# Moving the norm of the MLP's last eight input chunks from GpSimd to VectorE

## The diff under test

The norm of chunks 8 to 15 goes to VectorE, as the last work of step n for chunk n+3, with a semaphore of its own (`ht_late`) for the transpose to wait on. GpSimd keeps chunks 0 to 7, and its dispatches of the first five images follow one another.

```diff
                     def turn_h(n):
-                        w(pe, "ht_ready", n + 1)
+                        if n < AHEAD:
+                            w(pe, "ht_ready", n + 1)
+                        else:
+                            w(pe, "ht_late", n - AHEAD + 1)
                         w(pe, "h_low", n)
...
                         for j in range(BT):
                             for k in range(2):
                                 dispatch(pool, b, j, k)
-                            m = AHEAD + 2 * b + j // CT
-                            if m < CHUNKS:
-                                norm(m, j % CT)
...
+                    def norm(m):
+                        w(dve, "ht_turned", m - 1)
+                        for j in range(CT):
+                            t = m * CT + j
+                            ins = dve.tensor_scalar(ht[m % 2][:, j, :], res[:, t, :], sc_c2[:, t:t + 1], sc_d2[:, t:t + 1], ALU.mult, ALU.add)
+                        ins.then_inc(S["ht_late"], 1)
...
                         if n in route_of:
                             top(route_of[n])
+                        if n + 3 in range(AHEAD, CHUNKS):
+                            norm(n + 3)
...
-                    w(dve, "ht_ready", CHUNKS)
+                    w(dve, "ht_ready", AHEAD)
+                    w(dve, "ht_late", CHUNKS - AHEAD)
```

More of the change, by code:

```diff
@@ L1286, in conv_attn_moe @@
             S = {name: sem("m_" + name, ph) for name in
-                 ("ht_ready", "ht_turned", "h_full", "h_low", "up", "gelu", "down", "t1", "stats", "fold", "hx_ready",
+                 ("ht_ready", "ht_late", "ht_turned", "h_full", "h_low", "up", "gelu", "down", "t1", "stats", "fold", "hx_ready",
                   "names", "x_turned", "hc_ready", "logit", "top", "chosen", "ranked", "spot", "placed_", "counted", "chain",
@@ L1292, in conv_attn_moe @@
             STEP0, STEPS = -3, CHUNKS + 3
+            AHEAD = 8
             raw2 = res[:, 0:22, :].rearrange("p k c -> p (k c)")[:, 0:EXPERTS * HID].rearrange("p (e h) -> p e h", h=HID)
@@ L1556, in weights_low @@
                         pool.tensor_tensor(low, WHOLES[g % len(WHOLES)], dst.bitcast(F32), ALU.subtract).then_inc(S["w_low"], 1)
-                    AHEAD = 8
                     def norm(m, j):
```

## The computation

```python
# attention block, second half
h2 = layer_norm(x, norm2_g, norm2_b)
m = gelu(h2 @ W1.T + b1, approximate=False) @ W2.T + b2     # 128 -> 512 -> 128
t = t + x + m
# mixture of experts: top 2 of 8 experts for each token
logits = ln(t).reshape(-1, C) @ router_w.T
topk_probs, topk_idx = top_k(softmax(logits), 2)
...
h = silu(flat @ w1[e].T) * (flat @ w3[e].T); y = h @ w2[e].T
out = sum over the two experts of gate * y
```

## Where the time went without the edit

| | before |
|---|---|
| median of 3 runs | 1044.8 us (1044.72 to 1047.84) |
| profiled execution, its own time | 1044.63 us |
| span of its trace | 1042.8 us |
| mean granted TensorE clock | 0.888 |
| busy over the span: PE, DVE, ACT, POOL | 807.7, 624.5, 427.6, 490.3 us |
| busy from 472 to 572 us: PE, DVE, ACT, POOL | 81.40, 44.24, 38.88, 77.97 us |

### Profiler output for the unedited kernel

One profiled execution on the slowest core, in us unless ns is written; L12 is line 12 of the kernel. 1 busy time (PEld: TensorE's weight loads), 2 busy tenths in 40 slices (PEclk: granted clock), 3 DMA queues, 4 the chain that ended last, 5 costly groups with the idle time before them and its releaser, 6 DMA issues. The chain is left out here.

```text
span 1042.8 us, 20217 instructions
## 1 busy us (share of the span) xinstructions
PE 807.7 (77%) x5351; PEld 678.9 (65%) x5351; DVE 624.5 (60%) x2116; ACT 427.6 (41%) x1152; POOL 490.3 (47%) x566
## 2 busy tenths in 40 slices
PE   2698888568988895898887664887787999999900
PEld 1233333368878895787766454777777999999800
DVE  3489898666776675165353363443344767677748
ACT  2232422256566662665252342222222444444324
POOL 0010110057778886627777501455555444444425
PEclk9899999788999998799697875888889999999955
DMA  5101000210000000011111101322222222222159
GB/s 138 39 22 41 20 0 1 74 34 2 1 1 2 2 1 1 1 55 39 44 39 45 42 1 26 90 70 60 57 60 62 63 69 66 64 68 66 49 176 312
DMA packets 59894, 52.26 MB, mean 50 GB/s; under 512 B 9532, under 2 KB 53140, under 8 KB 59796
## 3 DMA queue, kind: packets, MB, share of 16 engines
q1 hardware_dynamic: 40640, 29.14, 10.2%
q0 software_dynamic: 8448, 17.45, 4.9%
q10 hardware_dynamic: 10708, 4.47, 1.6%
HBM read 28.34 MB, written 22.69 MB: 49 GB/s over the span
## 5 line engine op out<-in xcount | busy, mean ns | idle before, releaser
L1806 POOL DMA_INDIRECT mixed<-yt,sidx x136 | 130.4, 959 | 157.5 <-ACT yt L1902 107.5
L1244 POOL DMA_INDIRECT xs<-hx,didx x128 | 124.9, 976 | 104.7 <-POOLq L1335 45.5
L1866 PE MATMUL bank<-w2T,hmt 128*128 (+1 forms) x816 | 119.3, 284 | 0.0
L1902 ACT ACTIVATE yt<-bank 128x128 f32<-128x128 f32 x136 | 37.9, 278 | 177.2 <-PE bank L1866 134.3
L1915 DVE TENSOR_TENSOR hm<-bank,sl 128x342 f32<-128x342 f32 x136 | 69.9, 514 | 67.5 <-ACT sl L1891 36.7
L597 DVE TENSOR_TENSOR res<-bank,norm 128x512 f32<-128x512 f32 x144 | 95.1, 685 | 24.6 <-PE bank L427 22.8
L1866 PEld LDWEIGHTS bank<-w2T,hmt 128*128 128x128 f32 (+1 forms) x816 | 107.1, 200 | 0.5 <-issue 0.2
L496 POOL TENSOR_TENSOR redu<-redu_full,redu 32x512 fp32r<-32x512 f32 x16 | 20.2, 1275 | 146.8 <-ACT redu L470 146.8
L1857 PE MATMUL bank<-cst,hm 128*128 128x128 f32 (+1 forms) x408 | 70.5, 283 | 18.5 <-DVE hmt L1921 15.8
L1909 DVE TENSOR_TENSOR xl<-bank,xh 128x128 fp32r<-128x128 f32 x136 | 39.3, 289 | 70.5 <-ACT xh L1886 54.6
L1891 ACT ACTIVATE sl<-bank 128x342 f32<-128x342 f32 x136 | 62.4, 459 | 33.7 <-PE bank L1851 15.5
(11 more groups left out here) (302 smaller groups left out, 2104.7 us busy)
## 6 DMA issues: line engine op xcount, KB each, us to landing
xg<-xs SPq DMA_DIRECT2D x136, 65.0 KB
y<-mixed SPq DMA_DIRECT2D x16, 512.0 KB, 5.0
stage<-in_x SPq DMA_DIRECT2D x8, 512.0 KB, 4.2
out<-tok ACTq DMA_DIRECT2D x16, 256.0 KB, 4.9
mixed<-yt,sidx POOLq DMA_INDIRECT x136
xs<-hx,didx POOLq DMA_INDIRECT x128
res<-in_L_ffn_w SPq DMA_DIRECT2D x1, 1364.0 KB, 6.4
raw<-in_L_ffn_w SPq DMA_DIRECT2D x8, 128.0 KB
```

Of the source, the lines that this page charges most:

```text
L1244: pool.indirect_dma_start(xs, bass.IndirectOffsetOnAxis(didx[b % NX][:, j, k:k + 1], 0), hx[b % NX][:, j, :], None).then_inc(dispatched[b ...
L1806: pool.indirect_dma_start(mixed, bass.IndirectOffsetOnAxis(sidx[n % RY][:, :], 0), yt[n % RY][:, :], None).then_inc(scattered[n % RY], 16)
L1866: ins = pe.matmul(yb[n % 2][:, 0:P], hmt[n % 2][0:m, k, :], w2T[0:m, c], start=(k == 0), stop=(k == len(HT) - 1))
```

## A guess before measuring

No engine is full between 472 and 572 us; TensorE, working in order, stops for late operands. The direct gain of 3.9 us gives 1040.9 us, and one microsecond for the clock is counted: 1040 us, range 1028 to 1046.

## On the chip

The edit cost 1.6% of the run time.

The change makes the kernel slower: 1062.1 us as the median of 8 runs, against 1045.0 us before. The ratio is 1.0164 (95% interval 1.0149 to 1.0180), a loss of 17 us. The profiled execution after took 1064.2 us.

The account below looks back on a forecast made before the run.

Parts of the forecast that it names:

- GpSimd's norm is late for four transposes, 3.9 us: TensorE's transposes of chunks 8, 9, 12 and 13 wait 1.04, 1.13, 0.82 and 0.92 us; removing this gains 3.9 us.
- The norms fit into VectorE's idle time: Eight chunks' norms, estimated 1.4 us each and 11 us together, fit VectorE's idle time between routing and next residual.
- each chunk is ready within 0.2 us of when TensorE wants it: With VectorE norming, each chunk is ready within 0.2 us of when TensorE wants it.
- The dispatches become closer together, but nobody waits for them: GpSimd's dispatches become closer together, but nobody waits for them before the experts start.
- One microsecond of the gain was counted for a higher clock: Fewer TensorE gaps might return up to some 5 us in each of two slow stretches; only one microsecond is counted.
- the long wait belongs to ScalarE and the change doesn't touch it: TensorE's 3.76 us wait for ScalarE, after which transposes take 1.11 instead of 0.66 us, is untouched by the change.
- The strongest way to a slower kernel: VectorE's 11 us of norms, ahead of the residual, all land on the path, less 3.9 us: 1052 us; slower chance 0.11.

## Review

### Why the prediction was wrong

The prediction was 1040 us (1028 to 1046), faster; the kernel took 1062.1 us, ratio 1.0164 (1.0149 to 1.0180).

The main cause of the loss is the spacing of GpSimd's dispatches. With the norms gone they start 1.26 us apart instead of 1.47 us on average, and from about the ninth of an image's sixteen until some 3.5 us after the last has started TensorE, VectorE and ScalarE nearly stand still: TensorE was busy 21.0 of 66 us in five such stretches. In the first of them a ScalarE copy whose only operand had been ready since 482.73 us started at 496.35 us. Putting a dummy operation of GpSimd back between each two dispatches, with the norm still on VectorE, brought the time back to that of before (ratio 1.0005, 0.9977 to 1.0033). Putting one after every dispatch, so that dispatches start 1.7 us apart, removed the stops during the MLP work of these images and gave 1020.5 us (ratio 0.9737, 0.9695 to 0.9779).

- "GpSimd's norm is late for four transposes, 3.9 us": a right reading of the trace before. The gain couldn't be shown even where the spacing was kept: with a dummy operation after each two dispatches these waits were down to 1.1 us in all, and yet the interval allows at most 0.23%, or 2.4 us, below the kernel before. In the changed kernel late transposes waited 13.9 us instead.
- "The norms fit into VectorE's idle time": right on their cost, 1.11 us for a chunk against the estimated 1.4. Their presence on VectorE cost nothing that can be measured: with the dispatches spaced as before, the interval leaves at most 0.33%, or 3.5 us, for it. But "each chunk is ready within 0.2 us of when TensorE wants it" was wrong: the transposes of four chunks waited 0.77 to 6.99 us, and in a stretch of packed dispatches the routing ahead of the norm took 12.7 us instead of 3.3.
- "The dispatches become closer together, but nobody waits for them": this is the step that failed. It put the closer dispatches at nothing, and they cost the 17 us. It is true that no engine waits for their data at that time. Yet their rate was itself a cost for the other engines here. The norms between them looked like a delay for TensorE and also gave the spacing under which it kept working.
- One microsecond of the gain was counted for a higher clock, and no more, as "the long wait belongs to ScalarE and the change doesn't touch it" (TensorE waits 3.76 us for a copy of ScalarE's). The clock went the other way: its granted mean from 472 to 572 us fell from 0.85 to 0.80. The reason given for leaving out the rest was wrong too. ScalarE itself had been idle for 5.94 us marked "remote" just then, which looks like a milder stop of the same kind. With the dispatches 1.7 us apart TensorE's waits ahead of the transposes behind that ScalarE copy, 3.76 us in one image and 4.68 us in another, became 0.73 to 0.74 us in the first four images, the granted clock from 472 to 572 us was 0.99, and the time from the first dispatch to the first load of the experts' input shrank from 171.6 to 144.4 us. So the higher clock that the prediction held possible came from spacing the dispatches out; moving the norms alone lowered it.
- The strongest way to a slower kernel was given as the 11 us of norms on VectorE's path. It named the wrong carrier: moving the norm ahead of the routing on VectorE left the loss as it was (ratio 1.0182 to the kernel before, 1.0137 to 1.0227), and giving the norms back to GpSimd but ahead of the packed dispatches was no faster (1.0213, 1.0169 to 1.0257).

The trace before held the warning. Its fifth image has no chunk left to norm, its sixteen dispatches follow one another 1.26 us apart, and from 587 to 601 us TensorE is busy 5.52 of 14 us with 1.5 us of "issue" before single matmuls. The change makes each of the first five images like that one.

The Trainium skill, page "SBUF — State Buffer", section "SBUF: two separate sides", says that an operation of VectorE in a two-port mode keeps GpSimd from writing the descriptors of its transfers. The trace shows no sign of it here: the dispatch that started at 486.28 us beside VectorE's norm (486.30 to 487.41 us) took 0.96 us, and the next started after the usual 0.30 us. Whether the norm runs in such a mode the trace doesn't tell.

### What to carry to other kernels

Before work is taken from between a queue's transfers, look in the trace for a place where those transfers already stand close together, and read what the other engines do there. Here the sign was waits marked "issue" or "remote" on several engines at once, between instructions that need nothing from one another. A small filler between the transfers is then a cheap test, and may be a gain. Here the moved norms with a filler after every dispatch took 2.6% less than the kernel before, some 27 us, far more than the 3.9 us of the four waits that the change was aimed at. A filler in the kernel before, with the norms left on GpSimd, was not tried.

### What the runs showed of the hardware that was not expected

Indirect transfers of GpSimd, 128 rows each, slowed TensorE, VectorE and ScalarE though the DMA engines' share was only 0.13 to 0.15 in those stretches. At 1.26 us apart the stop came after about eight of them; at 1.47 us, in the kernel before, the stops were milder (TensorE busy 8.19 of 14 us from 486 to 500 us); at 1.7 us, at nearly the same DMA share (0.12 to 0.13), there was none. The fillers of these runs put both time and a GpSimd operation between the transfers. Where the time is longer, no stop shows without such an operation either: in the experts' stage of the kernel after, indirect transfers start 2.05 us apart from 824 to 844 us with no other operation of GpSimd between them, and TensorE is busy without a gap at a clock of 1.00 (columns: stretch in us, its length, then busy us and instructions of TensorE, its weight load, VectorE, ScalarE and GpSimd, granted clock, DMA share, GB/s):

```profile
824.00:844.00 20.00, 20.00 (x158) 19.81 (x157) 14.06 (x49) 8.86 (x30) 9.29 (x10) 1.00 0.23 65
```

Whether an empty gap of 0.45 us in place of the filler would have been enough was not tried.

In a stop the starts of different engines fall on a common step of about 0.7 us: VectorE's at 582.98, 584.38, 585.09, 587.22 and 587.92 us, and a weight load of TensorE's at the same 582.98. That looks like one shared thing that serves the engines in turn, but no run shows it, and what it is stays open. The Trainium skill, page "Runtime: NRT & Kernel Launch", section "Instruction fetch mechanics", says that an engine fetches its instructions in blocks of 16 KiB over a DMA queue of its own. The page of the profile agrees on the size (48 packets, 0.79 MB, on one such queue), and only two instruction packets are in the trace from 473 to 497 us of the kernel after. Late semaphores (the signals on which engines wait for one another) are not all of it, as matmuls of one product, which wait for none, start late too. Whether the stop holds up fetching or something else, and whether it goes by the number of transfers or by their bytes, was not tried.
